# Layout of the weighted expert outputs: channel by channel, experts side by side

## What was changed

The product of PSUM and coefficients is written as `[channel][expert]` instead of `[expert][channel]`. To do so the multiplication walks through PSUM with the experts innermost: consecutive reads lie 64 float32 values (256 bytes) apart. Its second operand, one coefficient repeated for 64 channels before, becomes the row of eight coefficients, repeated for every channel. It writes in order, and the sum over the experts reads in order, where it read 256 bytes apart before. The number of instructions, their element counts, buffers and semaphores stay as they were.

```diff
                 y = scratch[:, t % 4, :]
-                dve.tensor_tensor(y.rearrange("p (e c) -> p e c", e=EX),
-                                  ps[:, t % 4, :].rearrange("p (e c) -> p e c", e=EX), bc(coef[:, t, :], C), ALU.mult)\
+                dve.tensor_tensor(y.rearrange("p (c e) -> p c e", e=EX),
+                                  ps[:, t % 4, :].rearrange("p (e c) -> p c e", e=EX), row(coef[:, t, :], C), ALU.mult)\
                     .then_inc(sem("y_weighted"), 1)
                 dve.wait_ge(sem("y_weighted"), t + 1)
-                ch(dve.tensor_reduce(xp[:, t, :], y.rearrange("p (e c) -> p c e", e=EX), AX.X, ALU.add))
+                ch(dve.tensor_reduce(xp[:, t, :], y.rearrange("p (c e) -> p c e", e=EX), AX.X, ALU.add))
```

## What the kernel has to compute

```python
def _L1_ffn_ref(x, W1, b1, Wg, bg, Wd, bd):
    xf = x.reshape(-1, orig_shape[-1])
    H = jax.nn.gelu(xf @ W1 + b1, approximate=False)
    probs = jax.nn.softmax((H @ Wg + bg) / TEMP, axis=-1)
    assign = jnp.argmax(probs, axis=-1)
    out = jnp.zeros_like(xf)
    for e in range(Wd.shape[0]):              # 8 experts, C = 64, HID = 256
        y = H @ Wd[e] + bd[e]
        sel = (assign == e)[:, None]
        out = out + jnp.where(sel, probs[:, e:e + 1] * y, 0.0)
    return out.reshape(orig_shape)

h = h + _L1_ffn_ref(_layernorm(h, axis=-1), ...)
```

## Where the time went without the edit

| | |
|---|---|
| median of 3 runs | 982.55 us (982.03 to 987.8) |
| span of the profiled execution | 982.4 us |
| busy in the span | PE 711.3 us (72%), DVE 750.8 us (76%), ACT 546.5 us (56%), POOL 261.2 us (27%) |
| L1451, the multiplication, x32 | 22.1 us, mean 690 ns, first start 918.2, last 978.3 |
| L1455, the sum over experts, x32 | 32.9 us, mean 1029 ns |
| L1510, the matmuls, x128 | starts 912.1 to 972.8 |
| 940 to 960 us | PE busy 20.00 of 20 us, DVE 19.28, TensorE clock 1.00 |

### Profiler output for the unedited kernel

One profiled execution on the slowest core, in us unless ns is written; L12 is line 12 of the kernel. 1 busy time (PEld: TensorE's weight loads), 2 busy tenths in 40 slices (PEclk: granted clock), 3 DMA queues, 4 the chain that ended last, 5 costly groups with the idle time before them and its releaser, 6 DMA issues.

```text
span 982.4 us, 12535 instructions
## 1 busy us (share of the span) xinstructions
PE 711.3 (72%) x3718; PEld 420.0 (43%) x3749; DVE 750.8 (76%) x1063; ACT 546.5 (56%) x1218; POOL 261.2 (27%) x282
## 2 busy tenths in 40 slices
PE   0243942999899994589999999999372412659996
PEld 0131432444344443366666667666252202324542
DVE  0225926888688888579999999999669899672898
ACT  0134804988688882288778778887232372435000
POOL 7777840000000001033544553554000130100000
PEclk9985965999999998699999999999685665788998
DMA  2232110000000000100000000000000000000000
GB/s 23 23 21 24 15 12 0 0 0 0 1 0 0 0 0 7 37 1 2 0 0 0 0 0 0 0 1 1 1 0 1 0 0 0 1 0 1 1 21 21
DMA packets 18316, 5.25 MB, mean 5 GB/s; under 512 B 16336, under 2 KB 17264, under 8 KB 18288
## 3 DMA queue, kind: packets, MB, share of 16 engines
q0 software_dynamic: 3072, 2.50, 2.9%
q1 hardware_dynamic: 15216, 2.41, 1.4%
HBM read 3.84 MB, written 1.05 MB: 5 GB/s over the span
## 4 chain that ended last, share of the span: by engine, by line
PE 53%; DVE 23%; POOL 10%; issue 8%; ACT 5%; DVEq 0%; DMA 0%; ACTq 0%; POOLq 0%
POOL R L1634 10%; PE ps L570 9%; PE ps L562 5%; PE ps L563 5%; PE ps L826 4%; PE ps L805 4%; PE ps L781 3%; PE ps L846 3%; DVE R L1455 3%; PE ps L638 2%; PE ps L1510 2%; DVE R L1451 2%; ACT R L939 2%; PE ps L1483 2%; PE ps L1379 1%
## 5 line engine op out<-in xcount | busy, mean ns | idle before, releaser
L526 DVE TENSOR_TENSOR R<-R 128x1024 f16<-128x1024 f32 x128 | 156.8, 1225 | 36.4 <-ACT R L497 33.9
L939 ACT ACTIVATE R<-ps,R 128x128 f32<-128x128 f32 x512 | 146.4, 381 | 13.8 <-PE ps L826 8.6
L570 PE MATMUL ps<-R,F 128*128 128x512 f16 x512 | 130.7, 379 | 2.5 <-DVE R L526 2.5
L497 ACT ACTIVATE R<-ps 128x1024 f32<-128x1024 f32 x128 | 129.3, 1022 | 0.0
L562 PE MATMUL ps<-R 128*128 128x512 f16 x256 | 98.1, 383 | 4.8 <-ACT R L497 3.7
L563 PE MATMUL ps<-R 128*128 128x512 f16 x256 | 98.0, 383 | 0.0
L805 PE MATMUL ps<-KZ,qs 128*128 128x512 f32 x256 | 92.2, 442 | 1.1 <-ACT R L939 1.1
L1017 DVE COPY R<-ps 128x512 f32<-128x512 f32 x128 | 87.5, 685 | 7.0 <-PE ps L826 6.1
L1007 DVE TENSOR_REDUCE R<-ps 128x4 f32<-128x512 f32 x128 | 87.2, 682 | 7.1 <-PE ps L807 4.3
L826 PE MATMUL ps<-ident,R 128*128 128x128 f32 x512 | 77.6, 274 | 9.1 <-DVE R L1017 7.2
L495 ACT ACTIVATE R<-ps 128x1024 f16<-128x1024 f32 x64 | 65.5, 1023 | 29.2 <-PE ps L563 28.8
(11 more groups left out here) (330 smaller groups left out, 1507.2 us busy)
## 6 DMA issues: line engine op xcount, KB each, us to landing
R<-L_tok_fourier_table_dram,idx POOLq DMA_INDIRECT x32, 3.2
R<-in_L_ffn_wq_dram SPq DMA_DIRECT2D x32, 1.0 KB
R<-n_L_tok_visit_table_dram,idx POOLq DMA_INDIRECT x32, 2.9
R<-in_L_tok_emb_table_dram,idx POOLq DMA_INDIRECT x32, 3.2
F<-in_L_ffn_Wd_dram SPq DMA_DIRECT2D x2, 256.0 KB
out_dram<-h SPq DMA_DIRECT2D x1, 512.0 KB, 3.3
R<-in_L_ffn_fc_w_dram SPq DMA_DIRECT2D x16, 1.0 KB
cols<-in_L_ffn_fc_b_dram SPq DMA_DIRECT2D x16, 0.1 KB
```

Of the source, the lines that this page charges most:

```text
L497: act.activation(e32[:, u, :].rearrange("p (b n) -> p b n", b=2), s_in, ACT.Exp, scale=1.0 / FSCALE ** 2, accum_out=racc[:, bass.ds(it * ( ...
L526: dve.tensor_tensor(el[:, u, :], e32[:, u, :], eh[:, u, :], ALU.subtract)\
L570: pe.matmul(ps[:, 2 * slot + c, :], F4[:, bass.ds(j, 1), C:3 * C].rearrange("p t c -> p (t c)"), part[:, u, c * BANK:(c + 1) * BANK], star ...
L939: last = act.activation(Pb[:, e, g * P:(g + 1) * P], ps[:, e, g * P:(g + 1) * P], ACT.Exp, bias=negmax[:, e, g:g + 1])
```

## A guess before measuring

VectorE, tighter before, would end up waiting for TensorE, whose last pass ends near 972.8; 1.8 us of remaining work ends VectorE near 974.7 instead of 980.3. That gain of 5.6 us gives 977.0 us, range 975.5 to 983.5.

## Timing with the edit

New time over old: 0.9946, so faster.

The changed kernel took 978.93 us (median of 14 runs, 975.79 to 982.46) against 982.72 us (14 runs, 981.1 to 987.8) of the kernel before. The ratio is 0.9946, with a 95% interval of 0.993 to 0.9962: faster by 0.4 to 0.7%, about 5.3 us at the ratio's middle. The prediction was 977.0 us.

What follows compares the result with a forecast made beforehand.

Steps and rivals of the forecast that it cites:

- VectorE bounds the loop before: Last 64 us, 32 tiles: VectorE restarts its multiplication and sum every 1.79 us, TensorE needs 1.72 us a tile.
- The contiguous sum takes 0.69 us: Sum over experts on VectorE: reading in order, it should take about 0.69 us instead of 1.029 us, 0.34 us less.
- A strided read of PSUM is free for VectorE: VectorE's multiplication in the last 64 us: walking through PSUM with a stride was assumed free, so it stays at 0.69 us.
- 0.34 us more for the multiplication: Counter-case for VectorE's multiplication: the strided PSUM read costs the same 0.34 us, so the time stays at 982.5 us.
- a multiplication of 1.4 us: Counter-case for VectorE's strided PSUM read: a tile takes 2.16 us, 12 us more in all, 994 us.
- The row of eight coefficients, repeated 64 times, is free: Second operand of VectorE's multiplication: the repeated row adds nothing, as in another operation with one, at 0.425 us.
- TensorE caps the gain: Last 64 us: VectorE could save 10.9 us, but TensorE's last pass still ends near 972.8, allowing 5.6 us.
- The total: Whole kernel: 977.0 us, a gain of 5.6 us or 0.6%; chance of staying within 1% 0.92.

## Review

### Why the prediction was right

The main cause: the sum over experts lost the cost of reading SBUF in steps of 256 bytes (1029 to 686 ns each, 32 times), the multiplication took over the stride on its PSUM side at no cost (690 ns before and after), and TensorE's pace let about half of the 11 us freed reach the end. The loop went from 62.1 to 56.2 us, and the kernel to 0.9946 (0.993 to 0.9962) of its time, 978.93 against 982.72 us in the medians.

- **VectorE bounds the loop before.** Said from the periods: 1.79 us a tile on VectorE against 1.72 us on TensorE. Shown: with half of TensorE's matmuls left out of the kernel before, the loop stayed at 62.0 us.
- **The contiguous sum takes 0.69 us.** Said from reductions of the same size elsewhere in the kernel, 676 ns. Measured 686 ns. Those reductions alone could not tell a stride's cost from a cost of this reduction's shape. The run in which the sum kept its stride but read the PSUM bank did: 691 ns against 1029 ns from SBUF, with the same operation, shape and stride.
- **A strided read of PSUM is free for VectorE.** This was the one term that nothing measured beforehand supported: it was assumed and not derived, and whether the change gained or lost time hung on it. That it held is luck as far as the prediction goes. It was measured in two operations, at steps of 256 bytes: 690 ns for the multiplication, 691 ns for the reduction. The prediction named two ways in which it could fail, and neither occurred: 0.34 us more for the multiplication, which would have left the total unchanged, and a multiplication of 1.4 us, which would have made it 994 us.
- **The row of eight coefficients, repeated 64 times, is free.** Held: 690 ns with it, 690 ns with one coefficient repeated.
- **TensorE caps the gain.** VectorE alone could save 10.9 us; the prediction allowed 5.6 us of it, since TensorE's matmul passes from the fifth tile (tile 4) on need 51.2 us whatever VectorE does. In the changed kernel they took 51.1 us, from 923.74 to the start of the last one at 974.8 us, and the loop became 5.9 us shorter. With half of the matmuls left out of the changed kernel, the loop fell from 56.2 to 51.2 us, 10.9 us below that of the kernel before: all that VectorE offers. So 5.9 us reach the end and 5.0 us turn into waiting for TensorE: VectorE's idle time is 3.7 instead of 1.0 us before the multiplications and 2.4 instead of 0.1 us before the bias adds.
- **The total.** Said 977.0 us; the median is 978.93 us. The forecast was of a gain of 5.6 us; the medians show 3.8 us, and the ratio's interval on 982.72 us is 3.7 to 6.9 us. The loop's own length, from one profile of each kernel, carries the proof: the prediction let it end at 974.7 us from a begin at 918.2 us, 56.5 us, and it took 56.2 us. The stretches ahead of it, which the change leaves alone, shift its begin between 916.1 and 921.3 us from one execution to the next, almost as much as the gain. What makes it vary stays open. In the two profiles the changed kernel's delay arises ahead of the last layer, between 690 us (0.6 us behind the kernel before) and 830 us (3.9 us behind). Over its 14 runs the time goes with TensorE's mean granted clock: 0.886 in the four shortest (975.8 to 976.3 us), 0.880 in the five longest (981.0 to 982.5 us). Which of the two brings about the other is not shown.

What the experiments corrected is a belief held after the result and not part of the prediction: that only the sum's reading order mattered. With the PSUM read left in order and the products scattered into the same buffer in steps of 32 bytes, the sum took 686 ns all the same, but the multiplication took 1080 ns, the loop 63.6 us, and the kernel 1.0014 (0.9989 to 1.004) of its time before. Of the three placements measured, the walk through PSUM is free, the strided read of SBUF costs 0.34 us and the strided write into SBUF 0.39 us for 512 values. Not tried was to let TensorE deliver the channel-by-channel order, with the columns of the weights reordered.

The Trainium skill, page "SBUF — State Buffer", section "Door 1: The DMA port swizzle", states that SBUF has lines of 16 bytes, that consecutive accesses within a line run at full rate and that each access that crosses into a new line pays. The traces agree: every read of the sum before stood 256 bytes from the last and it took 1029 instead of 686 ns, and every write 32 bytes from the last cost 1080 instead of 690 ns. The same section gives PSUM lines of 8 bytes and says that non-contiguous patterns there slow down matmuls "significantly". Carried over to VectorE, this would have made the multiplication longer; at steps of 256 bytes VectorE's two operations measured 690 and 691 ns, so at this step it does not carry over. No run here shows a matmul with such a pattern.

### What to carry to other kernels

Where float32 data that VectorE takes out of PSUM has to change its order, let the operation that reads PSUM do the walk and keep both reads and writes of SBUF in order. Here a strided read of SBUF (256 bytes) took half of the operation's time on top (343 of 686 ns), a strided write (32 bytes) a little more (390 of 690 ns). Before counting a saved duration times its count, compare the period of the engine that is next: here TensorE's 1.72 us a tile stood right behind VectorE's 1.79 us. So the gain was little more than VectorE's lag behind TensorE, which four banks allow: the loop ended 7.5 us after the start of the last matmul pass before and 2.4 us after it in the changed kernel, 5.1 of the 5.9 us. To see such a cap, take work from the other engine in both kernels: no change in the kernel before (62.1 and 62.0 us) and 5.0 us in the changed one (56.2 and 51.2 us) is what a bottleneck that has moved looks like.

### What the runs showed of the hardware that was not expected

A strided float32 write of VectorE into SBUF costs as much as a strided read or a little more: 512 values in steps of 32 bytes made a multiplication of 690 ns last 1080 ns, where a read in steps of 256 bytes made a sum of 686 ns last 1029 ns. The run had been made in the expectation that writes are free. One step of each was tried, so from which step on it costs is not known. A read of PSUM in steps of 256 bytes cost VectorE nothing, in a multiplication (690 ns) and in a reduction (691 ns).
